# A two-layer transformer block on eight cores: negated maxima carried as contraction rows of the scores, and e4m3 rounding by exponent arithmetic on VectorE

**Profiler page.** One profiled execution on the slowest core, in us unless ns is written; L12 is line 12 of the kernel. 1 busy time (PEld: TensorE's weight loads), 2 busy tenths in 40 slices (PEclk: granted clock), 3 DMA queues, 4 the chain that ended last, 5 costly groups with the idle time before them and its releaser, 6 DMA issues.

```text
span 182.0 us, 2801 instructions; the slowest of 8 cores (176.9 to 182.0 us)
## 1 busy us (share of the span) xinstructions
PE 147.4 (81%) x968; PEld 126.3 (69%) x968; DVE 128.4 (71%) x245; ACT 108.2 (59%) x245; POOL 89.3 (49%) x119
## 2 busy tenths in 40 slices
PE   7597799967999989999893997969897682998133
PEld 7486578856998777788643996858795582996010
DVE  5339744987544517496998246999989999726992
ACT  3137945775564469997161659774977964017711
POOL 3689588657130450005718127888666687012520
PEclk9889855999555999999999699999999999589855
DMA  4899800000009999900000000000000000000001
GB/s 89 257 311 360 295 4 0 0 7 0 0 4 302 338 302 324 344 5 0 0 0 0 5 0 0 0 2 4 0 0 0 4 0 0 0 0 4 0 2 58
DMA packets 2720, 13.74 MB, mean 76 GB/s; under 512 B 777, under 2 KB 1554, under 8 KB 2194
## 3 DMA queue, kind: packets, MB, share of 16 engines
q1 hardware_dynamic: 2706, 13.56, 22.9%
HBM read 13.30 MB, written 0.26 MB: 75 GB/s over the span
## 4 chain that ended last, share of the span: by engine, by line
DVE 40%; PE 30%; ACT 12%; issue 9%; POOL 4%; DMA 2%; DVEq 0%; ACTq 0%
DVE gated_weights L1479 6%; PE bank L376 5%; PE bank L549 4%; PE bank L1289 3%; DVE top L845 3%; DVE w_big L1417 3%; DVE hidden L1066 3%; DVE probs_lo L763 3%; ACT vision_probs L1325 3%; ACT hidden L1011 3%; PE bank L550 2%; DVE g_act L1579 2%; PE bank L517 2%; PE bank L528 2%; DVE vision_den L1372 2%
## 5 line engine op out<-in xcount | busy, mean ns | idle before, releaser
L1470 POOL TENSOR_TENSOR w_is_big<-gated_raw,w_below 128x768 bf16<-128x768 f32 x8 | 15.9, 1988 | 23.6 <-DVE w_below L1412 23.6
L549 PE MATMUL bank<-q_t,blocks 128*128 128x128 f32 x64 | 18.6, 376 | 0.4 <-issue 0.4
L376 PE MATMUL bank<-ones 128*128 128x128 f32 x100 | 17.6, 346 | 1.2 <-DVE ones L769 1.0
L376 PEld LDWEIGHTS bank<-ones 128*128 128x128 f32 x100 | 16.8, 258 | 2.0 <-DVE ones L769 1.0
L1325 ACT ACTIVATE vision_probs<-vision_scores,vision_top 128x128 f32<-128x128 f32 x32 | 12.4, 391 | 9.3 <-DVE vision_top L1365 9.3
L549 PEld LDWEIGHTS bank<-q_t,blocks 128*128 128x128 f32 x64 | 16.8, 270 | 0.6 <-issue 0.6
L550 PE MATMUL bank<-neg_top_t,pick 128*128 128x128 bf16 x64 | 16.8, 280 | 0.0
L639 ACT ACTIVATE probs<-bank 128x512 f32<-128x512 f32 x16 | 9.6, 597 | 9.9 <-PE bank L550 9.8
L1178 POOL TENSOR_TENSOR wq_low<-vis_qo,wq_high 128x512 fp32r<-128x512 f32 x8 | 10.5, 1321 | 9.9 <-ACT wq_high L1172 9.9
L763 POOL TENSOR_TENSOR probs_lo<-probs,probs_hi 128x512 f16<-128x512 f32 x8 | 9.7, 1210 | 10.7 <-ACT probs_hi L640 10.4
L845 DVE TENSOR_REDUCE top<-bank 128x4 f32<-128x512 f32 x16 | 10.6, 685 | 5.9 <-PE bank L528 5.9
(11 more groups left out here) (230 smaller groups left out, 463.0 us busy)
## 6 DMA issues: line engine op xcount, KB each, us to landing
vis_qo<-in_vis SPq DMA_DIRECT2D x1, 4096.0 KB, 16.0
gated_raw<-in_gated SPq DMA_DIRECT2D x1, 3072.0 KB, 19.4
moe<-in_moe SPq DMA_DIRECT2D x1, 2688.0 KB, 16.4
vis<-in_vis SPq DMA_DIRECT2D x1, 1024.0 KB, 7.8
front<-in_front SPq DMA_DIRECT2D x3, 256.0 KB, 5.5
moe<-in_moe SPq DMA_DIRECT2D x1, 520.0 KB, 9.2
rows<-in_rows SPq DMA_DIRECT2D x1, 388.0 KB, 6.3
x<-in_x SPq DMA_DIRECT2D x1, 256.0 KB, 3.1
```

What stands on the lines that cost most here:

```text
L376: last = pe.matmul(o[:, 0:P], t.ones[:], t.ones[:], start=True, stop=True)
L549: pe.matmul(part, t.rope_blocks[g][:, gu, r, :], self.qt[b][:, u, :], start=True, stop=False, skip_group_check=True)
L1470: pool.tensor_tensor(self.is_big[i % self.N][:], self.raw(i), self.below[i % self.N][:], ALU.subtract).then_inc(sem("w_marked"), 1)
```

**Timings so far.**

- time, median of 3 runs: 183.89 us (182.79 to 184.15)
- the profiled execution: 183.81 us, span of its slowest core 182.0 us, of all cores 176.9 to 182.0 us
- busy share of the span: TensorE 81%, VectorE 71%, ScalarE 59%, GpSimd 49%
- first attention, scores and mixing: 23.7 to 53.7 us; granted clock 0.51 until 31.3, 0.95 until 46.4, 0.50 until 53.7
- experts end, three chunks: 83.5 to 94.1 us; VectorE busy 8.70 us
- second attention: 94.1 to 157.8 us
- its part from 121.0 to 154.2 us: TensorE busy 25.64, VectorE 31.79, ScalarE 24.51, GpSimd 23.47 us
- last layer after its norm: 164.0 to 182.0 us

**Task.**

```python
x = x + rope_attention(layernorm(x), ctx)          # 32 heads of 8: logits = q k / sqrt(8), softmax, values, Wout
x = x + experts(layernorm(x))                      # router, top 2 of 8 experts, shared and core branches
x = x + vision_attention(layernorm(x), ctx, mask)  # 16 heads of 128, 8 key/value heads, Wo
x = x + gated(layernorm(x))

def gated(x):                                      # 256 -> 2 x 1024 -> 256
    gate = dot(e4m3(x), e4m3(w_gating[0]))         # results in bfloat16
    up   = dot(e4m3(x), e4m3(w_gating[1]))
    return dot(e4m3(gelu(gate) * up), e4m3(w_linear))
```

**Modification.** The negated maxima no longer have a product of their own. VectorE writes their high and low part into two free rows of the query's slot in the stack, the same two rows of the key's slot hold 1.0, and after the maxima are known the query stack is turned a second time (four float32 tiles in a group instead of one bfloat16 tile) and copied over the turned queries. The score product then contains the subtraction.

The e4m3 rounding no longer uses the fp8 type or GpSimd. ScalarE multiplies a chunk by 2^20; VectorE masks out the exponent and sets the top mantissa bit, adds this number to the weight and subtracts it again, which rounds at the right bit. The result is the negative of the rounded weight, and the signs are undone where the products are copied out. The rounding of a chunk stands in one step; before, its join stood one step after its cut. For the activations the same is done in bfloat16 on VectorE alone. The constants of the old way, GpSimd's part of the last layer and ScalarE's casts there go.

```diff
     for b in range(NB):
-        pool.memset(rope.stack[b][:, :, 3 * HD0:SLOT].bitcast(F32), 0.0).then_inc(t.sem("stacks_cleared"), 1)
-        pool.memset(rope.neg[b][:], 0.0).then_inc(t.sem("neg_cleared"), 1)
+        pool.memset(rope.stack[b][:, 0:H0, 3 * HD0:SLOT].bitcast(F32), 0.0).then_inc(t.sem("stacks_cleared"), 1)
+        pool.memset(rope.stack[b][:, H0:2 * H0, 3 * HD0:3 * HD0 + 2].bitcast(F32), 1.0).then_inc(t.sem("stacks_cleared"), 1)
+        pool.memset(rope.stack[b][:, H0:2 * H0, 3 * HD0 + 2:SLOT].bitcast(F32), 0.0).then_inc(t.sem("stacks_cleared"), 1)
...
-        pe.wait_ge(sem("constants_ready"), 1)
         pe.wait_ge(sem("neg_top_ready"), g + 1)
         o = ps.claim(pe, ("neg", g))
-        ps.fill(pe.transpose(o[:].bitcast(BF16)[:, 0:P], self.neg[b][:, half].rearrange("p n h -> p (n h)"), t.ident16[:]), ("neg", g))
+        for u in range(GUNITS):
+            h = GHEADS * half + PER * u
+            last = pe.transpose(o[:, u * P:(u + 1) * P],
+                                self.stack[b][:, h:h + PER, :].rearrange("p h s -> p (h s)").bitcast(F32), t.ident[:])
+        ps.fill(last, ("neg", g))
 
     def scores(self, pe, n):
         t, ps, sem = self.t, self.t.ps, self.t.sem
         b, u, g, gu = self.unit(n)
         if gu == 0:
-            pe.wait_ge(sem("pick_ready"), 3)
             ps.wait_emptied(pe, ("neg", g))
         o = ps.claim(pe, ("score", n))
         for r in range(PER):
-            h = PER * gu + r
-            part = o[:, r * P:(r + 1) * P]
-            pe.matmul(part, t.rope_blocks[g][:, gu, r, :], self.qt[b][:, u, :], start=True, stop=False, skip_group_check=True)
-            last = pe.matmul(part, t.pick[:, h:h + 1].to_broadcast([P, P]), self.neg_t[g][:], start=False, stop=True,
-                             skip_group_check=True)
+            last = pe.matmul(o[:, r * P:(r + 1) * P], t.rope_blocks[g][:, gu, r, :], self.qt[b][:, u, :], start=True, stop=True)
         ps.fill(last, ("score", n))
...
-        ps.empty(act.activation(self.neg_t[g][:], ps[("neg", g)][:].bitcast(BF16)[:, 0:P], ACT.Copy), ("neg", g))
+        ps.empty(act.activation(self.qt[b][:, half * GUNITS:(half + 1) * GUNITS, :].rearrange("p u n -> p (u n)"),
+                                ps[("neg", g)][:], ACT.Copy), ("neg", g))
...
-        top, neg = self.top[b][:, half * GHEADS:(half + 1) * GHEADS], self.neg[b]
-        dve.wait_ge(sem("neg_cleared"), NB)
-        c.step(dve, dve.tensor_scalar(neg[:, half, 0, :], top, -1.0, None, ALU.mult))
-        dve.scalar_tensor_tensor(neg[:, half, 1, :], top, -1.0, neg[:, half, 0, :], ALU.mult, ALU.subtract).then_inc(sem("neg_top_ready"), 1)
+        heads = slice(half * GHEADS, (half + 1) * GHEADS)
+        top, slots = self.top[b][:, heads], self.stack[b][:, heads, :]
+        c.step(dve, dve.tensor_scalar(slots[:, :, 3 * HD0], top, -1.0, None, ALU.mult))
+        dve.scalar_tensor_tensor(slots[:, :, 3 * HD0 + 1], top, -1.0, slots[:, :, 3 * HD0].bitcast(F32), ALU.mult, ALU.subtract)\
+            .then_inc(sem("neg_top_ready"), 1)
...
-            chunks.cast(act, i)
-            chunks.copy(act, i)
+            chunks.scale(act, i)
...
-        chunks.cut(dve, 0)
         for i in range(chunks.EARLY):
-            if i + 1 < chunks.EARLY:
-                chunks.cut(dve, i + 1)
-            chunks.join(dve, i)
+            chunks.round(dve, i)
...
-                chunks.cut(dve, i)
-            for i in chunks.at_step(s - 1):
-                chunks.join(dve, i)
+                chunks.round(dve, i)
...
-def e4m3_below(eng, x, below):
-
-    limit = 247.0 if x.dtype == BF16 else float(np.nextafter(np.float32(248), np.float32(0)))
-    return eng.tensor_scalar(below, x, limit, -limit, ALU.min, ALU.max)
-
-
-def e4m3_big(eng, x, big):
-
-    return eng.tensor_scalar(big, x, ROUND * 32, ROUND * 32, ALU.add, ALU.subtract)
+MANTISSA_ROOM = 20
+SMALLEST = -6
+
+
+def binade(dve, x, to, whole):
+
+    keep, half = (0x7F800000, 0x00400000) if whole is I32 else (0x7F80, 0x0040)
+    return dve.tensor_scalar(to.bitcast(whole), x.bitcast(whole), keep, half, ALU.bitwise_and, ALU.bitwise_or)
 
 
 class GatedWeights:
...
-    def cast(self, act, i):
+    def scale(self, act, i):
         sem = self.t.sem
         if i == 0:
             act.wait_ge(sem("gated_loaded"), 16)
         if i >= self.N:
-            act.wait_ge(sem("w_copied"), i - self.N + 1)
-        act.activation(self.small[i % self.N][:], self.raw(i), ACT.Copy, saturate=False).then_inc(sem("w_small_ready"), 1)
-
-    def copy(self, act, i):
-        sem = self.t.sem
-        act.wait_ge(sem("w_small_ready"), i + 1)
-        act.activation(self.to(i), self.small[i % self.N][:], ACT.Copy).then_inc(sem("w_copied"), 1)
-
-    def cut(self, dve, i):
-        sem = self.t.sem
-        if i == 0:
-            dve.wait_ge(sem("gated_loaded"), 16)
+            act.wait_ge(sem("w_room_ready"), i - self.N + 1)
+        act.activation(self.scaled[i % self.N][:], self.raw(i), ACT.Copy, scale=2.0 ** MANTISSA_ROOM).then_inc(sem("w_scaled_ready"), 1)
+
+    def round(self, dve, i):
+        sem, raw, room = self.t.sem, self.raw(i), self.room[i % self.N][:]
+        low = 1.5 * 2.0 ** (MANTISSA_ROOM + SMALLEST)
+        dve.wait_ge(sem("w_scaled_ready"), i + 1)
         if i >= self.N:
-            dve.wait_ge(sem("w_marked"), i - self.N + 1)
-        e4m3_below(dve, self.raw(i), self.below[i % self.N][:]).then_inc(sem("w_cut"), 1)
-
-    def mark(self, pool, i):
-        sem = self.t.sem
-        pool.wait_ge(sem("w_cut"), i + 1)
-        if i >= self.N:
-            pool.wait_ge(sem("w_joined"), i - self.N + 1)
-        pool.tensor_tensor(self.is_big[i % self.N][:], self.raw(i), self.below[i % self.N][:], ALU.subtract).then_inc(sem("w_marked"), 1)
-
-    def join(self, dve, i):
-        sem = self.t.sem
-        if i >= 1:
-            dve.wait_ge(sem("w_joined"), i)
-        self.t.dve.step(dve, e4m3_big(dve, self.raw(i), self.big[:]))
-        dve.wait_ge(sem("w_copied"), i + 1)
-        dve.wait_ge(sem("w_marked"), i + 1)
-        dve.copy_predicated(self.to(i), self.is_big[i % self.N][:].bitcast(U16), self.big[:]).then_inc(sem("w_joined"), 1)
+            dve.wait_ge(sem("w_rounded"), i - self.N + 1)
+        binade(dve, self.scaled[i % self.N][:], room, I32).then_inc(sem("w_room_ready"), 1)
+        dve.wait_ge(sem("w_room_ready"), i + 1)
+        dve.scalar_tensor_tensor(raw, room, low, raw, ALU.max, ALU.add).then_inc(sem("w_summed"), 1)
+        dve.wait_ge(sem("w_summed"), i + 1)
+        dve.scalar_tensor_tensor(self.to(i), room, low, raw, ALU.max, ALU.subtract).then_inc(sem("w_rounded"), 1)
...
-        for i in range(self.PAIRS + 1):
-            if i < self.PAIRS:
-                ps.wait_filled(act, ("gate", i))
-                ps.empty(act.activation(self.gate[i][:], ps[("gate", i)][:], ACT.Copy), ("gate", i))
-                if i not in self.UP_ON_DVE:
-                    ps.wait_filled(act, ("up", i))
-                    ps.empty(act.activation(self.up[i][:], ps[("up", i)][:], ACT.Copy), ("up", i))
-                ps.wait_emptied(act, ("gate", i))
-                act.activation(self.gate[i][:], self.gate[i][:], ACT.Gelu_apprx_tanh).then_inc(sem("gelu_ready"), 1)
-            if i >= 1:
-                act.wait_ge(sem("prod_ready"), i)
-                act.activation(self.p8[i - 1][:], self.prod[i - 1][:], ACT.Copy, saturate=False).then_inc(sem("p8_ready"), 1)
+        for i in range(self.PAIRS):
+            ps.wait_filled(act, ("gate", i))
+            ps.empty(act.activation(self.gate[i][:], ps[("gate", i)][:], ACT.Copy, scale=-1.0), ("gate", i))
+            if i not in self.UP_ON_DVE:
+                ps.wait_filled(act, ("up", i))
+                ps.empty(act.activation(self.up[i][:], ps[("up", i)][:], ACT.Copy, scale=-1.0), ("up", i))
+            ps.wait_emptied(act, ("gate", i))
+            act.activation(self.gate[i][:], self.gate[i][:], ACT.Gelu_apprx_tanh).then_inc(sem("gelu_ready"), 1)
         for b in range(NB):
             ps.wait_filled(act, ("sum", "out", b))
-            ps.empty(act.activation(self.res[:, b, :], ps[("sum", "out", b)][:, 0:D], ACT.Copy), ("sum", "out", b))
-
-    def pool(self, pool):
-        sem = self.t.sem
-        for i in range(self.PAIRS):
-            pool.wait_ge(sem("prod_parts"), 2 * i + 1)
-            pool.tensor_tensor(self.is_big[i][:], self.prod[i][:], self.below[i][:], ALU.subtract).then_inc(sem("prod_marked"), 1)
+            ps.empty(act.activation(self.res[:, b, :], ps[("sum", "out", b)][:, 0:D], ACT.Copy, scale=-1.0), ("sum", "out", b))
 
...
-        for i in range(self.PAIRS + 1):
-            if i < self.PAIRS:
-                if i in self.UP_ON_DVE:
-                    ps.wait_filled(dve, ("up", i))
-                    ps.empty(dve.tensor_copy(self.up[i][:], ps[("up", i)][:]), ("up", i))
-                ps.wait_emptied(dve, ("up", i))
-                dve.wait_ge(sem("gelu_ready"), i + 1)
```

(65 more changed lines are left out.)

**Predicted.** VectorE was taken to bound most changed stages, TensorE the two ends of the first attention; savings of 1.5 + 1.9 + 1.5 + 2.9 = 7.8 us gave 176 us, predicted as 176.3 us, between 172.5 and 180.5 us.

**Outcome.** The edit saved 3.1% of the run time.

The changed kernel takes 176.94 us, the median of 4 runs (176.45 to 178.21), beside 183.71 us for the kernel before in the same comparison. The ratio is 0.9685 with a 95% interval of 0.9641 to 0.9729, so about 5.8 us less (the two medians lie 6.8 us apart). The profiled execution took 178.21 us with a span of 176.4 us. Medians can contain executions disturbed by a lower clock; the ratios leave those out.

What follows compares the result with a forecast made beforehand.

Steps and rivals of the forecast that it cites:

- the first attention: First attention: dropped product gives 4 us over seven or eight TensorE-paced units, less wider turn and copies; net 1.5 us less.
- the experts' end: After the experts: three chunks fall from 10.6 to about 8 us, of which 1.9 us arrives.
- the second attention: Second attention: rounding drops by about 4 us, but VectorE waits for ScalarE's scaling in three steps; net 1.5 us less.
- the last layer: Tail: a pair on VectorE falls from 2.9 to 2.05 us; the last activation comes 2.9 us earlier.
- The chunk's price: Weight chunk on VectorE: 0.56 us for masks and about 0.96 us for each of two full-width additions, 2.5 us.
- TensorE then works until 95, so only 1.9 us arrives: After the experts: TensorE delivers the sums only at about 91.6, then works until 95, limiting the saving to 1.9 us.
- its own terms, 4 us less three times 0.9: First attention: 4 us saved; 0.6 us more turning and 0.3 us more copying in each of about three groups.
- 4 us of cheaper rounding: Second attention, VectorE: the rounding drops by about 4 us with less contention.
- three waits of 1.1 us for ScalarE's scaling: Second attention: VectorE waits for same-step scaling behind four exponentials, about 1.1 us in each of three steps.

**Why the prediction was right, and where it was wrong.**

The forecast was 176.3 us, between 172.5 and 180.5 us, as a sum of 1.5 + 1.9 + 1.5 + 2.9 us saved in the first attention, at the experts' end, in the second attention and in the last layer; 176.94 us was measured. That the total is so close is partly luck: the second attention's term had the wrong sign, 4.3 us away from what came, and the experts' end, the last layer and the last norm gave 1.9 us more than was counted for them.

**The main cause.** The kernel is faster because GpSimd's marking of the large values has gone from beside VectorE. The experts' end and the last layer became 2.74 and 3.23 us shorter, together as much as the whole gain. With a GpSimd subtraction of the old size put back beside each chunk and each pair, with nobody waiting for it, the changed kernel took 190.17 us, and the experts' end went from 8.66 back to 11.55 us and the last layer from 12.03 back to 14.98 us; before the change they took 11.40 and 15.26 us. The other way round, the kernel before with the marking left out and all of VectorE's and ScalarE's work kept took 172.81 us, with 8.66 and 12.08 us in these stretches. In the last layer the cost was three casts of 1.39 us that take 0.42 us without GpSimd, 2.9 us in all. After the experts it was two predicated copies of 2.45 us that take 0.96 us alone, and one wait of 1.80 us for the first mark. The exponent arithmetic itself brings next to nothing: it is the way to do without GpSimd, and the old operations without GpSimd would have been 4 us faster still, if nobody had to mark.

The Trainium skill has a rule for this in "SBUF — State Buffer", section "Who interferes with whom": VectorE and GpSimd share a pair of ports, an operation of VectorE with two SBUF inputs contends for it with a GpSimd operation that reads SBUF, one in a mode that uses both ports contends too, and whoever issues first has the pair for the whole instruction. This case's traces agree: an addition with two SBUF inputs that began while GpSimd worked took 2.10 us instead of 0.96 us, and one that began 0.11 us before GpSimd kept its 0.96 us.

**The last layer** was to give 2.9 us, since the cast of 1.39 us goes and a pair falls from 2.9 to 2.05 us. It gave 3.23 us: the products of two pairs stand 1.91 us apart in the profile after. The mechanism was as forecast and the size a little small. The last norm gave 0.72 us more, which was not foreseen: see the last section.

**The experts' end** was to give 1.9 us. It gave 2.74 us, and the norm behind it another 0.35 us. The chunk's price was right (2.5 us), and so was that VectorE would then meet TensorE's sums: it waited 0.37 us for them. The mis-sized step is "TensorE then works until 95, so only 1.9 us arrives". That work (eight products of another input) was not on the path: before the change TensorE, done with it and with eight products that only keep it busy, stood idle for 2.01 us until VectorE's norm gave it the next tile at 98.34 us. In the changed kernel it starts 8.4 us after the last hidden tile as before, and the next tile comes already at 95.79 us.

**The first attention** was to give 1.5 us (its own terms, 4 us less three times 0.9, give 1.3). From the first to the last score product it gave 2.41 us in the two traces, and the way to the first product is 0.63 us longer. With this part of the change alone the kernel took 182.11 us, 1.1 us less than before (0.3 to 1.9 us), so the whole was sized about right. The 2.41 us are too large for it: with the old attention and the new rounding the same stretch took 26.46 us instead of 27.85 us, at a granted clock of 0.83 instead of 0.73.

**The second attention** was to give 1.5 us, as 4 us of cheaper rounding less three waits of 1.1 us for ScalarE's scaling, which is 0.7 us and not 1.5. It lost 2.75 us. This is the step that failed, on both sides. VectorE's busy time fell by 2.5 us and not by 4 (from 46.1 to 43.6 us, means over the cores), and its idle time rose by 5.2 us and not by 3.3. The waits for the scaling were 1.86, 1.26 and 1.26 us on the slowest core; a further 1.6 us there is VectorE waiting for ScalarE's exponentials, which the forecast did not count. With the scaling moved to the end of the step before, the stretch fell by 2.0 us to 56.88 us. As to the work, it was taken for granted that contention ends when the marking does, but GpSimd goes on with its two or three other operations per step (1.0 to 1.3 us each) in this stage. The new rounding has two full-width additions of 0.96 us in a chunk where the old had one predicated copy of that length, and each of them can meet GpSimd: one took 2.06 us in the changed kernel, and 1.94 and 1.93 us one after the other when the scaling came early. The old operations, without the marking, took 50.36 us in this stretch, 6.5 us less than the new ones without the scaling's waits; 4.7 us of that is less busy time of VectorE and 1.8 us less idle time. How much is the longer addition, how much its meeting with GpSimd, how much that the old rounding was spread over two steps, and how much that TensorE's granted clock was 1.00 there against 0.91, was not taken apart.

**What to carry to other kernels.**

Before you shorten VectorE's work, look at which of its operations are longer than their shortest copy in the same trace, and at what GpSimd does meanwhile: here, after the experts, a GpSimd subtraction of 2.2 us that nobody waited for cost VectorE over 1 us each time. When a multi-engine chain is folded onto one engine, keep the feeding operation a step ahead in the other engine's program order, or the work saved returns as waiting (4.4 us here). And try the old operations without the third engine before new arithmetic is written: that kernel was the faster of the two by 4 us, though with masks of zeros it is a bound and not a replacement.

**What the runs showed of the hardware that was not expected.**

The stretching depends on which began first. With a GpSimd subtraction put back beside each chunk, an addition of VectorE begun at 82.19 us kept its 0.96 us although GpSimd began at 82.30 us; the next one, begun at 83.18 us with GpSimd busy until 84.47 us, took 2.10 us. It also goes the other way: with the scaling moved one step earlier, GpSimd's subtraction of 128x512, usually 1.30 us, took 2.02 us when it began inside one of two additions of VectorE in a row.

```profile
109.93 1.63 POOL L1168 TENSOR_TENSOR wo_low<-vis_qo,wo_high 128x512 fp32r<-128x512 f32 x1
111.50 2.02 POOL L1168 TENSOR_TENSOR wq_low<-vis_qo,wq_high 128x512 fp32r<-128x512 f32 x1
```

Even an operation on 4 columns is held: the scaling of the maxima took 1.05 us instead of 0.17 us in the changed kernel, since it began inside one of GpSimd's operations. VectorE's operations of 128x512 that read TensorE's results from PSUM kept their 0.67 to 0.69 us beside GpSimd in every profile.

TensorE's clock over the last norm changed too, and no single wait explains it. On the slowest core before the change TensorE stood idle for 3.42 us ahead of the last projection of the second attention, and its granted clock over the norm that follows (158.30 to 164.07 us) was 0.77: half speed (1.2 GHz) until 160.3 us, full speed (2.4 GHz) from 161.3 us. On the slowest core after the change it stood idle for 1.13 us there, and the clock over the same norm was 1.00. The 28 products that only keep TensorE busy took 3.12 us instead of 4.65 us in the chain, and the norm became 0.72 us shorter in the mean over the cores. But the length of this one wait does not decide it: two cores of the kernel before also stood idle for 3.4 us there and had 1.00 over the norm, and two cores of the changed kernel with 0.9 and 0.7 us had 0.81. What does decide it stays open.
